# Second-layer constants laid out by the host and loaded in a few large transfers, in a two-layer attention kernel

## The chip, the cores and the metric

One Trainium2 chip, one NeuronCore. The metric is device time in microseconds (us) of one execution of the program, the median of several runs. The core's engines are TensorE (PE in the profile, with PEld for its weight loads), VectorE (DVE), ScalarE (ACT), GpSimd (POOL) and SyncE (SP), which here issues nearly all transfers. A name with a q behind it (SPq, ACTq) is the engine's own instruction queue, seen here when it issues a transfer.

## The reference, cut to what matters

Two layers over a batch of 16 sequences of 256 tokens with 256 features, all in float32. Layer 0 is one attention with 16 heads of width 64; layer 1 is a decoder block with 16 heads of width 16: self-attention, cross-attention to the context, and a two-layer perceptron, each followed by a residual and a layer norm.

```python
# layer 0: queries from x, keys and values from ctx
q, k, v = x @ Wq + bq, ctx @ Wk + bk, ctx @ Wv + bv          # 256 -> 16 x 64
x0 = layernorm(softmax(q k^T / 8, mask) v @ Wo + bo + x) * gamma + beta
# layer 1
x1 = layernorm(x0 + attention(x0, x0, x0, tgt_mask) @ o_w + o_b) * ln1_g + ln1_b      # q_w, k_w, v_w
x2 = layernorm(x1 + attention(x1, ctx, ctx) @ co_w + co_b) * ln2_g + ln2_b            # cq_w, ck_w, cv_w
x3 = layernorm(x2 + relu(x2 @ lin1_w + lin1_b) @ lin2_w + lin2_b) * ln3_g + ln3_b
```

The eight weights q, k, v, o, cq, ck, cv, co of layer 1 are 256 x 256 each (256 KB). Its biases have 256 values, lin1_b has 1024, and the norm gains and shifts (gamma, beta, ln1 to ln3) have 256 each.

## The kernel before

The instructions of each engine are written out by hand in one long program, without a loop on the chip. A software pipeline over batches has five streams: x (first projections of the next batch), a (layer 0's attention, stage A), b (self-attention, stage B), c (cross-attention, stage C) and m (perceptron). A `Body` is one turn of the pipeline, and `schedule` gives the order of its steps, which each engine walks through in that order, taking only its own part. The first body holds stream x alone, for batch 0; the second holds x for batch 1 and a for batch 0 (`body.present == {"x", "a"}`); the third adds b. The first two bodies and the start of the third fill the first 85 us.

A pair of heads goes through: scores on PE (L800, into `ps_s`), masking and row extreme on DVE (L1105), exponential on ACT (L930), reciprocal on DVE (L1115), normalizing on POOL (L1229), transposes on PE (L824, into `ps_t`), copies of these by DVE (L1136, first pair of a quad) and ACT (L940, second pair), and, once for two pairs, the weighing of the values on PE (L847, into `ps_av`), which ACT takes out (L951). Between these stand jobs, matmul groups with the weights: q, k, v (one quarter of layer 0's projection each), kc and vc (cross-attention's keys and values from the context), wo, and those of layer 1 (ks, qs, vs, os, qc, oc, h, y). A job's result lies in one of three `ps_g` banks and is taken out by the engine that `DVE_JOBS` or `ACT_JOBS` names.

Towards the end of the second body PE's order is: the jobs kc, v 3, vc; the transposes of pairs 5 and 6; the weighing of the third quad; the transposes of pair 7; the weighing of the fourth quad; wo; then q 0, k 0, q 1, k 1 of the next batch. For kc, DVE runs `split` (L1048 and L1053), which writes the keys as a high and a low part to `k_hl`.

Constants reach the chip as follows.

- SP first issues x, the context, layer 0's weights in quarters, the masks, `row_bo0` and Wo (L602 to L615).
- Then come 44 transfers for layer 1's constants: eight from DRAM to DRAM that sort four biases by elements of 4 bytes (L618); ten for the eight weights (L625, L627); fifteen that fill `col` tiles, with one value to a partition and column, by elements of 4 bytes (L630 to L641); eight norm rows and three bias rows, each read once for every one of the 128 partitions (L647, L649). The perceptron's weights follow (L650, L651), and after them SP's part of the bodies: batch 1's x and mask (L509, L511), the saving of kc's keys (L534) and of vc's values, batch 1's columns (L519, L522), and so on.
- ACT issues three column loads of layer 0's biases, of 1024 elements of 4 bytes each, before its first work (L889).
- Four weights (q, k, cq, ck) land in tiles that are not in use yet, and POOL copies them into channel order in 16 instructions (L1177) at step k 3 of the second body. PE's kc waits for the sorted `ck`.
- One semaphore, `small`, counts 29 of the transfers (`col`, norm and bias rows). DVE waits for all of them before the `split` of kc in batch 0:

```python
if isinstance(b, int) and b == 0:
    dve.wait_ge(w_in["small"], 16 * small)
```

- At the end of the second body DVE adds three bias rows to norm rows (`constants_of_layer1`, L990), and ACT and POOL wait for `small` too.

Of the kernel before, what the change touches and what calls it, by code (L numbers as in the profile page):

```python
# [1 line left out]

# [29 lines left out]


# [300 lines left out]
def program(nc, io):  # L334
    with ExitStack() as ctx:
# [3 lines left out]
        def sem(name):  # L339
# [4 lines left out]
        w1 = {n: sb("w_" + n, [P, DT, D]) for n in ("q", "k", "v", "o", "cq", "ck", "cv", "co")}  # L344
# [3 lines left out]
        col = {n: sb("col_" + n, [P, k]) for n, k in  # L348
               (("bq0", PAIRS), ("bk0", PAIRS), ("bv0", PAIRS), ("q", DT), ("k", DT), ("cq", DT),
                ("ck", DT), ("v", DT), ("cv", DT), ("l1", FF // P), ("g0", DT), ("b0", DT),  # L350
                ("g1", DT), ("b1", DT), ("g2", DT), ("b2", DT))}
        row = {n: sb("row_" + n, [P, D]) for n in
               ("bo0", "g0", "b0", "g1", "b1", "g2", "b2", "g3", "b3")}
# [39 lines left out]
        unsorted = {"q": v1["B"], "k": v1["C"], "cq": ctx1["B"], "ck": ctx1["C"]}  # L393
# [9 lines left out]
        w_in = {n: sem("w_in_" + n) for n in ("bias0", "bias_v", "bo0", "out0", "attn1", "mlp", "small", "mask")}  # L403
# [8 lines left out]
        w_sorted, bias_sorted = sem("w_sorted"), sem("bias_sorted")  # L412
# [4 lines left out]
        small = len(col) - 3 + 2 + len(row) - 1 + 3  # L417
# [38 lines left out]
        column = lambda n: io[n].rearrange("(k p) -> p k", p=P)  # L456

        sorted_bias = {n: nc.dram_tensor("bias_" + n, (DT, P), F32) for n in ("q", "k", "cq", "ck")}
# [44 lines left out]
        def _(sp):  # L503
# [112 lines left out]
            for n in sorted_bias:  # L616
                for k in range(DT):
                    sp.dma_start(sorted_bias[n][k].rearrange("(r c) -> r c", c=PAIRS),  # L618
                                 io[f"{L1}{n}_b"].rearrange("(k c r) -> k r c", c=PAIRS, r=DH1)[k],
                                 allow_slow_non_contiguous=True).then_inc(bias_sorted, 16)  # L620
            for n in w1:
                if n in ("o", "co"):
                    by_rows = io[f"{L1}{n}_w"].rearrange("(e g q) n -> e q g n", e=2, q=HALF)
                    for e in range(2):
                        sp.dma_start(w1[n][HALF * e:HALF * (e + 1), :, :], by_rows[e]).then_inc(w_in["attn1"], 16)  # L625
                else:
                    sp.dma_start(unsorted.get(n, w1[n])[:, :, :], wide(f"{L1}{n}_w")).then_inc(w_in["attn1"], 16)  # L627
            for n, src in (("g0", L0 + "gamma"), ("b0", L0 + "beta"), ("g1", L1 + "ln1_g"),
                           ("b1", L1 + "ln1_b"), ("g2", L1 + "ln2_g"), ("b2", L1 + "ln2_b")):
                sp.dma_start(col[n][:, :], column(src), allow_slow_non_contiguous=True  # L630
                             ).then_inc(w_in["small"], 16)
            sp.dma_start(col["l1"][:, :], column(L1 + "lin1_b"), allow_slow_non_contiguous=True
                         ).then_inc(w_in["small"], 16)
            for n in sorted_bias:
                sp.wait_ge(bias_sorted, 16 * DT * len(sorted_bias))
                sp.dma_start(col[n][:, :], sorted_bias[n].rearrange("k p -> p k"), allow_slow_non_contiguous=True
                             ).then_inc(w_in["small"], 16)
            for n in ("v", "cv"):
                by_rows = io[f"{L1}{n}_b"].rearrange("(e g q) -> e q g", e=2, q=HALF)
                for e in range(2):  # L640
                    sp.dma_start(col[n][HALF * e:HALF * (e + 1), :], by_rows[e], allow_slow_non_contiguous=True  # L641
                                 ).then_inc(w_in["small"], 16)
            for n, src in (("g0", L0 + "gamma"), ("b0", L0 + "beta"),
                           ("g1", L1 + "ln1_g"),
                           ("b1", L1 + "ln1_b"), ("g2", L1 + "ln2_g"), ("b2", L1 + "ln2_b"),
                           ("g3", L1 + "ln3_g"), ("b3", L1 + "ln3_b")):
                sp.dma_start(row[n][:, :], io[src].partition_broadcast(P)).then_inc(w_in["small"], 16)  # L647
            for n, src in (("o", L1 + "o_b"), ("co", L1 + "co_b"), ("l2", L1 + "lin2_b")):
                sp.dma_start(landing[n], io[src].partition_broadcast(P)).then_inc(w_in["small"], 16)  # L649
# [21 lines left out]
        def _(pe):  # L671
# [49 lines left out]
            def job(body, step):  # L721
# [18 lines left out]
                elif name == "kc":  # L740
                    if first:
                        pe.wait_ge(w_sorted, len(unsorted))
                    last = columns_out(ps, w1["ck"], 0, c_t)
                elif name == "vc":
                    if first:
                        pe.wait_ge(w_in["attn1"], 16 * (len(w1) + 2))
# [140 lines left out]
        def _(act):  # L887
            for n in ("bq", "bk", "bv"):
                act.dma_start(col[n + "0"][:, :], column(L0 + n), allow_slow_non_contiguous=True  # L889
                              ).then_inc(w_in["bias_v" if n == "bv" else "bias0"], 16)  # L890
# [51 lines left out]
            def evac_weighed(body, step):  # L942
                _, s, quad, _ = step
                b = body.batch(step)
                if s == "A":
                    act.wait_ge(weighed[s], count(b, QUADS, quad + 1))
                    if isinstance(b, int) and b == 0:
                        act.wait_ge(w_in["bias_v"], 16)
# [308 lines left out]
```

## Time and profile before

| | us |
|---|---|
| median of 3 runs | 1821.75 |
| their range | 1821.02 to 1824.36 |
| the profiled execution | 1826.15 |
| its span, first to last instruction | 1824.3 |

The mean granted TensorE clock of the profiled execution is 0.985 of full speed. The span is what the views of the trace cover; the difference of 1.85 us to the profiled execution's own time lies around it. The profiled execution is 4.4 us above the median of the runs.

### The profile page before, as it was taken

The numbers are of one execution on the slowest core, as the hardware profiler recorded it, in microseconds if no ns is written. First come the engines' busy times: TensorE is split into PE (matmuls) and PEld (weight loads), VectorE is DVE, ScalarE is ACT, GpSimd is POOL, SyncE is SP. The second block draws the span as 40 slices with busy tenths as digits, with TensorE's granted clock in tenths as the row PEclk, the third lists the DMA queues.
The fourth block names the chain that finished last, engine by engine and source line by source line (L and its number), as shares of the span: only waits on it lengthen the run. The fifth ranks groups of instructions, "written<-read, shape, count | busy, mean of one in ns | idle before, by whom it ended". The sixth has DMA issues, their size and how long they took to land.

```text
span 1824.3 us, 36986 instructions
## 1 busy us (share of the span) xinstructions
PE 1719.5 (94%) x11328; PEld 1287.7 (71%) x11328; DVE 1269.6 (70%) x4778; ACT 1190.3 (65%) x3985; POOL 990.9 (54%) x1030
## 2 busy tenths in 40 slices
PE   7999999999999999999999999999999999998887
PEld 5776677777777677777777777677777777776556
DVE  3465667786868668686776868678686867667763
ACT  3364766667676666767666676766667677566752
POOL 3252655657465464746556474555657565455742
PEclk9999999999999999999999999999999999998899
DMA  7432327585766758576585757658575766613010
GB/s 167 143 106 84 107 67 230 172 273 161 238 204 200 245 170 272 161 244 206 178 266 181 249 159 236 209 181 280 173 251 163 226 223 182 202 59 139 30 58 12
DMA packets 227521, 324.12 MB, mean 178 GB/s; under 512 B 31744, under 2 KB 196352, under 8 KB 219136
## 3 DMA queue, kind: packets, MB, share of 16 engines
q1 hardware_dynamic: 224208, 321.75, 55.5%
q8 instruction: 95, 1.56, 0.4%
q14 instruction: 98, 0.80, 0.2%
q10 hardware_dynamic: 3120, 0.01, 0.1%
HBM read 170.69 MB, written 151.00 MB: 176 GB/s over the span
## 4 chain that ended last, share of the span: by engine, by line
PE 77%; DVE 6%; DMA 5%; ACT 5%; SPq 5%; issue 2%; POOL 0%; POOLq 0%; DVEq 0%
PE ps_g L681 45%; PE ps_t L824 10%; PE ps_t L847 8%; PE ps_s L800 8%; ACT prob L930 3%; PE ps_av L800 3%; DMA prob_b<-p_kept 3%; PE ps_av L847 3%; DVE prob L1105 2%; DMA p_kept<-blocks 2%; SPq L593 1%; PE ps_g L687 1%; DVE res_ln L1081 1%; DVE prob_b L1136 1%; SPq L576 1%
## 5 line engine op out<-in xcount | busy, mean ns | idle before, releaser
L1229 POOL TENSOR_TENSOR prob<-prob,recip 128x512 f32<-128x512 f32 x768 | 788.4, 1049 | 670.5 <-DVE recip L1115 670.4
L930 ACT ACTIVATE prob<-prob,ext 128x256 f32<-128x256 f32 x1536 | 757.2, 499 | 11.7 <-DVE ext L1105 11.5
L940 ACT ACTIVATE prob_t<-ps_t 128x512 f32<-128x512 f32 x384 | 226.3, 594 | 398.1 <-PE ps_t L824 397.3
L824 PE MATMUL ps_t<-ident,prob 128*128 128x128 f32 x1920 | 304.6, 283 | 7.6 <-DVE prob_b L1136 5.4
L930 ACT ACTIVATION_READ_ACCUMULATOR prob<-prob,ext 128x1 f32 x1536 | 295.5, 192 | 0.0
L824 PEld LDWEIGHTS ps_t<-ident,prob 128*128 128x128 f32 x1920 | 216.9, 142 | 94.2 <-issue 51.6
L1105 DVE CUSTOM_DVE_ANT_0 prob<-ps_s,mask_a 128x256 f32<-128x256 f32 x392 | 145.3, 421 | 88.3 <-PE ps_s L800 70.6
L1127 DVE STREAM_TRANSPOSE blocks<-prob 128x512 f32<-128x512 f32 x288 | 183.9, 676 | 3.2 <-POOL prob L1229 2.3
L1105 DVE CUSTOM_DVE_ANT_0 prob<-ps_s,zero 128x256 f32<-128x256 f32 x392 | 144.4, 418 | 45.3 <-PE ps_av L800 37.3
L1105 DVE CUSTOM_DVE_ANT_0 prob<-ps_s,mask_b 128x256 f32<-128x256 f32 x368 | 135.9, 417 | 24.5 <-PE ps_s L800 14.8
L800 PE MATMUL ps_s<-k_ctx,q 64*128 64x256 f32 x784 | 144.8, 402 | 7.3 <-DVE ext L1105 3.0
L681 PE MATMUL ps_g<-wo,k_ctx 128*128 128x256 f32 x512 | 122.7, 396 | 22.6 <-ACT k_ctx L951 21.6
L681 PE MATMUL ps_g<-x_t,wq 128*128 128x256 f32 x512 | 124.3, 386 | 7.2 <-DMA wq<-L_xattn_Wq 7.2
L681 PEld LDWEIGHTS ps_g<-wo,k_ctx 128*128 128x128 f32 x512 | 98.4, 197 | 41.0 <-issue 26.1
L1105 DVE DVE_READ_ACCUMULATOR2_ANT ext<- 128x1 f32 x1536 | 126.5, 82 | 0.0
L681 PE MATMUL ps_g<-c_t,wk 128*128 128x256 f32 x512 | 126.0, 389 | 0.0
L681 PE MATMUL ps_g<-x_t,wl 128*128 128x256 f32 x512 | 123.1, 384 | 1.2 <-ACT x_t L909 1.2
L681 PE MATMUL ps_g<-wv,c_t 128*128 128x256 f32 x512 | 121.0, 379 | 0.0
L681 PE MATMUL ps_g<-wl,h_t 128*128 128x256 f32 x512 | 116.6, 382 | 2.0 <-issue 2.0
L800 PEld LDWEIGHTS ps_s<-k_ctx,q 64*128 64x128 f32 x784 | 87.5, 186 | 34.5 <-issue 30.7
L681 PEld LDWEIGHTS ps_g<-x_t,wq 128*128 128x128 f32 x512 | 94.9, 192 | 20.8 <-issue 7.9
L681 PEld LDWEIGHTS ps_g<-c_t,wk 128*128 128x128 f32 x512 | 93.6, 192 | 18.2 <-issue 4.3
(116 smaller groups left out, 2980.9 us busy)
## 6 DMA issues: line engine op xcount, KB each, us to landing
p_kept<-blocks SPq DMA_DIRECT2D x576, 128.0 KB, 2.4
prob_b<-p_kept SPq DMA_DIRECT2D x144, 512.0 KB, 3.4
k_parts_C<-k_hl SPq DMA_DIRECT2D x64, 256.0 KB, 3.1
k_parts_B<-k_hl SPq DMA_DIRECT2D x64, 256.0 KB, 3.1
q_parts_B<-q_hl SPq DMA_DIRECT2D x64, 256.0 KB, 3.5
k_B<-k_parts_B SPq DMA_DIRECT2D x16, 1024.0 KB, 7.6
q_B<-q_parts_B SPq DMA_DIRECT2D x16, 1024.0 KB, 7.7
q_parts_C<-k_hl SPq DMA_DIRECT2D x64, 256.0 KB, 4.7
```

The lines of the kernel that those rows point to most:

```text
L576: sp.dma_start(q_parts[s][:, part].rearrange("e r c t -> (r c) e t"), parts[:, part // 2]).then_inc(q_saved[s], 16)
L593: sp.dma_start(by_key[q], blocks[q * SLOT:(q + 1) * SLOT, :, :]).then_inc(spilled, 16)
L681: last = nc.tensor.matmul(out, lhs[i], rhs[i], start=i == 0, stop=i == n - 1)
L687: last = nc.tensor.transpose(ps[:, d, t * P:(t + 1) * P], src[:, t, d * P:(d + 1) * P], ident[:, :])
L800: last = nc.tensor.matmul(two(score_bank(body, step, e))[:, t, :], q[r, t * P:(t + 1) * P], k[r], start=True, stop=True)
L824: last = nc.tensor.transpose(two(ps_t[e])[:, kt, qt * P:(qt + 1) * P], src[:, e, qt, kt * P:(kt + 1) * P], ident[:, :])
L847: return nc.tensor.matmul(out, w, turned_pair, start=kt == 0, stop=kt == TT - 1, **tile)
L930: last = nc.scalar.activation(tile, tile, ACT.Exp, bias=ext[:, slot, e, t:t + 1], scale=-1.0, accum_out=sums[:, slot, e, t:t + 1])
L940: nc.scalar.activation(prob_t[:, e], two(ps_t[e]), ACT.Copy).then_inc(copied_second, 1)
L1105: last = nc.vector.tensor_tensor_reduce(out=prob[:, slot, e, t, :], in0=two(score_bank(body, step, e))[:, t, :], in1=mask, scale=-SCALE[s] ...
L1127: last = nc.vector.transpose(out[:, kt], src[:, kt])
L1229: nc.gpsimd.tensor_tensor(rows, rows, recip[:, slot, e].unsqueeze(2) .to_broadcast([P, TT, TOK]), ALU.mult).then_inc(normed[s], 1)
```

## The change

The host lays out layer 1's constants in the order in which the kernel keeps them, in four arrays:

- `cols1`: all 56 columns of all `col` tiles, layer 0's biases included, 224 bytes to a partition. ACT loads it in one transfer before its first work, in place of three.
- `weights1`: the eight weights, q, k, cq and ck already in channel order, 16 KB to a partition (2 MB).
- `rows1`: the eight norm rows, 8 KB, read for each of the 128 partitions (1 MB written).
- `bias_rows`: three bias rows, 3 KB, read for each partition (384 KB written).

SP issues the last three right after Wo, in place of 44 transfers, and then goes on as before. The tiles are now slices of `w_l1`, `columns` and `rows`. POOL's sort is gone. kc waits for `weights1` itself. The wait for `small` ahead of the `split` is gone, and ACT's two other waits with it; DVE waits for `rows1` and `bias_rows` only at the end of the second body. The arithmetic on the chip stays as it is.

```diff
-        w1 = {n: sb("w_" + n, [P, DT, D]) for n in ("q", "k", "v", "o", "cq", "ck", "cv", "co")}
+        w_l1 = sb("w_l1", [P, len(W1), DT, D])
+        w1 = {n: w_l1[:, i] for i, n in enumerate(W1)}
...
+        columns = sb("columns", [P, sum(COLS.values())])
+        first_col = dict(zip(COLS, itertools.accumulate(COLS.values(), initial=0)))
+        col = {n: columns[:, c:c + COLS[n]] for n, c in first_col.items()}
+        row_bo0, rows = sb("row_bo0", [P, D]), sb("rows", [P, len(ROWS), D])
...
             sp.dma_start(wo0[:, :, :], wide(L0 + "Wo")).then_inc(w_in["out0"], 16)
-            for n in sorted_bias:
-                for k in range(DT):
-                    sp.dma_start(sorted_bias[n][k].rearrange("(r c) -> r c", c=PAIRS),
...
-            for n in w1:
...
-            for n, src in (("o", L1 + "o_b"), ("co", L1 + "co_b"), ("l2", L1 + "lin2_b")):
-                sp.dma_start(landing[n], io[src].partition_broadcast(P)).then_inc(w_in["small"], 16)
+            sp.dma_start(w_l1[:, :, :, :].rearrange("p n d c -> p (n d c)"), io["weights1"]).then_inc(w_in["attn1"], 16)
+            sp.dma_start(rows[:, :, :].rearrange("p n c -> p (n c)"), io["rows1"].partition_broadcast(P)
+                         ).then_inc(w_in["rows"], 16)
+            sp.dma_start(h_t[:, DT:DT + 3, :].rearrange("p n c -> p (n c)"), io["bias_rows"].partition_broadcast(P)
+                         ).then_inc(w_in["rows"], 16)
             sp.dma_start(wl1[:, :, :], wide(L1 + "lin1_w")).then_inc(w_in["mlp"], 16)
...
                 elif name == "kc":
                     if first:
-                        pe.wait_ge(w_sorted, len(unsorted))
+                        pe.wait_ge(w_in["attn1"], 16)
...
         def _(act):
-            for n in ("bq", "bk", "bv"):
-                act.dma_start(col[n + "0"][:, :], column(L0 + n), allow_slow_non_contiguous=True
-                              ).then_inc(w_in["bias_v" if n == "bv" else "bias0"], 16)
-            act.wait_ge(w_in["bias0"], 32)
+            act.dma_start(columns[:, :], io["cols1"]).then_inc(w_in["cols"], 16)
+            act.wait_ge(w_in["cols"], 16)
...
             def constants_of_layer1():
-                dve.wait_ge(w_in["small"], 16 * small)
+                dve.wait_ge(w_in["rows"], 32)
...
-                if isinstance(b, int) and b == 0:
-                    dve.wait_ge(w_in["small"], 16 * small)
...
-            def sort_weights():
-
-                pool.wait_ge(w_in["attn1"], 16 * (len(w1) + 2))
-                for n, w in unsorted.items():
-                    for d in range(DT):
-                        for m in range(2):
-                            last = nc.gpsimd.tensor_copy(
```

## Rows read from the trace of the kernel before

**Rows 1.** The page: busy time by engine, and shares of the chain that ended last.

```profile
PE 1719.5 (94%) x11328; PEld 1287.7 (71%) x11328; DVE 1269.6 (70%) x4778; ACT 1190.3 (65%) x3985; POOL 990.9 (54%) x1030
...
PE 77%; DVE 6%; DMA 5%; ACT 5%; SPq 5%; issue 2%; POOL 0%; POOLq 0%; DVEq 0%
```

**Rows 2.** That chain in order of time, 0 to 200 us: start us, us, what.

```profile
23.98 6.07 SPq L627
...
51.63 7.87 DMA h_t<-L_xattn_lin_b
...
61.96 2.05 POOL prob L1229 x2
64.05 0.66 PE ps_t L824 x4
...
65.44 1.95 PE ps_av L847 x16
...
68.36 14.06 PE ps_g L681 x64
```

**Rows 3.** DMA queues, 0 to 8 us (q1 SP's, q10 ACT's): packets, MB, share of 16 engines.

```profile
q1 hardware_dynamic: 1481, 1.24, 49.2%
q10 hardware_dynamic: 2976, 0.01, 20.6%
```

**Rows 4.** Timeline, 0 to 17 us: start us, us, engine, line, operation [idle before <-releaser].

```profile
1.78 0.47 SPq L607 DMA_DIRECT2D wq<-L_xattn_Wq  x1
...
7.24 3.75 PE L681 MATMUL ps_g<-x_t,wq 128*128 128x256 f32 x8 [7.24 <-DMA wq<-L_xattn_Wq]
...
13.91 1.28 ACT L917 ACT_TABLE_LOAD   x1 [13.91 <-PE ps_g L681]
...
16.20 1.13 PE L800 MATMUL ps_s<-k_ctx,q 64*128 64x256 f32 x8 [0.64 <-ACT k_ctx L917]
```

**Rows 5.** Busy time by stretch: us, engines, then granted clock, DMA share, GB/s.

```profile
8.00:22.00 14.00, 13.36 (x56) 10.18 (x54) 4.65 (x19) 4.83 (x14) 1.29 (x1) 1.00 1.02 308
22.00:34.00 12.00, 10.19 (x61) 7.78 (x60) 6.69 (x25) 6.49 (x26) 6.12 (x6) 1.00 0.60 31
...
42.00:47.00 5.00, 4.02 (x22) 3.05 (x21) 0.96 (x2) 0.84 (x2) 4.33 (x13) 1.00 0.27 2
47.00:58.00 11.00, 10.30 (x66) 8.11 (x65) 4.38 (x20) 5.84 (x20) 5.22 (x8) 1.00 0.71 124
```

**Rows 6.** Timeline, 26 to 34 us.

```profile
26.72 1.89 PE L681 MATMUL ps_g<-c_t,wk 128*128 128x256 f32 x8
...
30.83 0.42 DVE L1105 CUSTOM_DVE_ANT_0 prob<-ps_s,mask_a 128x256 f32<-128x256 f32 x1 [3.62 <-remote]
...
31.64 0.84 ACT L917 ACTIVATE k_ctx<-ps_g,col_bk 128x256 f32<-128x256 f32 x2 [5.31 <-remote]
...
32.58 1.13 PE L800 MATMUL ps_s<-k_ctx,q 64*128 64x256 f32 x8 [1.81 <-ACT k_ctx L917]
```

**Rows 7.** DMA queues, 38 to 40 us: the instruction queue's packets.

```profile
q14 instruction: 2, 0.02, 2.9%
```

**Rows 8.** Timeline, 37 to 72 us: POOL's sort, and kc to the last weighing.

```profile
46.71 1.42 POOL L1177 COPY w_ck<-ctx_C 128x128 f32<-128x128 f32 x4
...
48.85 2.04 POOL L1229 TENSOR_TENSOR prob<-prob,recip 128x512 f32<-128x512 f32 x2 [0.72 <-DVE recip L1115]
...
52.85 1.89 PE L681 MATMUL ps_g<-c_t,w_ck 128*128 128x256 f32 x8
...
56.31 1.89 PE L681 MATMUL ps_g<-w_cv,c_t 128*128 128x256 f32 x8
...
59.60 0.69 DVE L1048 TENSOR_TENSOR k_hl<-ps_g,col_ck 128x512 fp32r<-128x512 f32 x1 [5.86 <-DMA h_t<-L_xattn_lin_b]
...
60.94 1.03 PE L847 MATMUL ps_av<-prob_t,v 128*64 128x256 f32 x8
...
64.75 0.60 ACT L940 ACTIVATE prob_t<-ps_t 128x512 f32<-128x512 f32 x1 [0.40 <-PE ps_t L824]
```

**Rows 9.** Timeline, 68 to 84 us: the next batch's first job, and the first reader of bias rows.

```profile
75.35 1.89 PE L681 MATMUL ps_g<-x_t,wq 128*128 128x256 f32 x8
...
81.33 1.08 DVE L990 TENSOR_TENSOR row_b<-row_b,h_t 128x256 f32<-128x256 f32 x3
```

More of the change, by code:

```diff
@@ L401, in program @@
         two = lambda t: t[:, :].rearrange("p (a n) -> p a n", a=2)
-        w_in = {n: sem("w_in_" + n) for n in ("bias0", "bias_v", "bo0", "out0", "attn1", "mlp", "small", "mask")}
+        w_in = {n: sem("w_in_" + n) for n in ("cols", "bo0", "out0", "attn1", "mlp", "rows", "mask")}
         w_in0 = {n: [sem(f"w_in_{n}0_{i}") for i in range(4)] for n in "qkv"}
@@ L628, in _ @@
[L628 to L647, printed above, removed]
@@ L1169, in _ @@
             pool.wait_ge(dve_const, 1)
-            def sort_weights():
-                pool.wait_ge(w_in["attn1"], 16 * (len(w1) + 2))
-                for n, w in unsorted.items():
-                    for d in range(DT):
-                        for m in range(2):
-                            last = nc.gpsimd.tensor_copy(
-                                w1[n][:, d, m * P:(m + 1) * P].rearrange("p (r c) -> p r c", r=DH1),
-                                w[:, d, m * P:(m + 1) * P].rearrange("p (c r) -> p r c", r=DH1))
-                    last.then_inc(w_sorted, 1)
             def job(body, step):
                 _, name, i, _ = step
-                if body.present == {"x", "a"} and (name, i) == ("k", 3):
-                    sort_weights()
                 if name not in LN_AFTER:
@@ L1236, in _, with laid_out @@
                 if body.present == {"x", "a"}:
-                    pool.wait_ge(w_in["small"], 16 * small)
+                    pool.wait_ge(w_in["rows"], 32)
                     pool.wait_ge(dve_const, 2)
 _OUT = (BATCH, TOK, D)
+def laid_out(inputs):
+    given = {n: np.asarray(a) for n, a in inputs.items()}
+    L0, L1 = "L0_xattn_", "L1_xattn_"
+    by_row = lambda b: b.reshape(-1, P).T
+    by_channel = lambda w: np.swapaxes(w.reshape(*w.shape[:-1], DT, PAIRS, DH1), -1, -2).reshape(w.shape)
+    by_half = lambda w: np.swapaxes(w.reshape(2, DT, HALF, *w.shape[1:]), 0, 1).reshape(w.shape)
+    norms = {"g0": L0 + "gamma", "b0": L0 + "beta", **{
+        f"{k}{i}": f"{L1}ln{i}_{k}" for i in (1, 2, 3) for k in "gb"}}
+    weights = {n: given[f"{L1}{n}_w"] for n in W1}
+    weights.update({n: by_channel(weights[n]) for n in ("q", "k", "cq", "ck")})
+    weights.update({n: by_half(weights[n]) for n in ("o", "co")})
+    cols = {n + "0": given[L0 + n] for n in ("bq", "bk", "bv")}
+    cols.update({n: by_channel(given[f"{L1}{n}_b"]) for n in ("q", "k", "cq", "ck")})
+    cols.update({n: by_half(given[f"{L1}{n}_b"]) for n in ("v", "cv")})
+    cols.update({"l1": given[L1 + "lin1_b"], **{n: given[norms[n]] for n in norms if n[1] != "3"}})
+    arrays = {n: given[n] for n in ("x", "mask_BxSxS2_bf0", "mask_SxS_ik1", L0 + "Wq", L0 + "Wk", L0 + "Wv",
+                                    L0 + "Wo", L0 + "bo", L1 + "lin1_w", L1 + "lin2_w")}
+    arrays["x_cols"] = np.swapaxes(given["x"], 1, 2)
+    arrays["ctx_cols"] = np.swapaxes(given["ctx_1024"], 1, 2)
+    arrays["cols1"] = np.concatenate([by_row(cols[n]) for n in COLS], axis=1)
+    arrays["weights1"] = np.stack([np.swapaxes(weights[n].reshape(DT, P, D), 0, 1) for n in W1], axis=1).reshape(P, -1)
+    arrays["rows1"] = np.concatenate([given[norms[n]] for n in ROWS])
+    arrays["bias_rows"] = np.concatenate([given[f"{L1}{n}_b"] for n in ("o", "co", "lin2")])
+    return {n: np.ascontiguousarray(a) for n, a in arrays.items()}
 def kernel(**inputs):
```

36 lines of the change are left out of this document (9 added, 27 removed).

## The prediction

> **What bounds the kernel now.** I read the page first, for the bound over the whole run. PE is busy for 1719.5 of 1824.3 us, and the chain that ended last lies on PE for 77% [rows 1]. No stretch after the start depends on layer 1's loads, so the change can only shift the moment from which PE runs on at its own pace. The question is how much earlier PE gets there, and that moment has to be found.
>
> The chain in order of time gives it. For its first 60 us the chain is not on PE: it runs through SP's queue, issue after issue, with one of 6.07 us at 23.98, ends in the landing of the last bias row (51.63, 7.87 us) and goes on over DVE, POOL's normalizing of pair 7 at 61.96 and its transposes at 64.05 to the weighing at 65.44 and to wo at 68.36, from where PE runs for 14.06 us without a break [rows 2]. So the 5% of the chain that SPq holds [rows 1] is exactly what the change removes. It would be a mistake to book those 5%, some 90 us, or even 50 us, as gain: PE worked for most of that time beside the loads. In the stretches from 8 to 58 us that rows 5 shows, PE is busy for 37.9 of 42 us (13.36 + 10.19 + 4.02 + 10.30). What can be won is only what PE itself stood still for, before 68.36. I looked for these pauses in the timeline and found three that hang on the loads: the start, one at 31 to 32.6 us, and one just before 65.44.
>
> **The start.** PE's first matmul begins at 7.24, released by the landing of the first quarter of Wq, which SP issued at 1.78 [rows 4]. Until 8 us ACT's queue moves 0.01 MB in 2976 packets, which hold 20.6% of the sixteen DMA engines' time: 0.206 x 8 = 1.65 us of all engines [rows 3]. These are the three column loads by elements of 4 bytes. The one transfer in their place has a row for each of 128 partitions; at the same time per packet that is 128/2976 x 1.65 = 0.07 us. As x, the context and Wq go through the same engines, they gain 1.58 us if all of it lay ahead of Wq's landing. Lower bound: nothing, if Wq's time is latency. Upper bound: of the 5.46 us from Wq's issue to the first matmul, other transfers on SP's own queue keep a part in any case; I let at most 2.5 us go, a little under half. Most packets lie before 7.24, so I take the near value, **1.6 us**. What follows is a chain from PE to ACT's table load (13.91) to the first scores (16.20) [rows 4], which moves with it.
>
> **The pause at 31 us.** DVE stands still for 3.62 us in the middle of a pair and ACT for 5.31 us, both put down to "remote", a release that the trace doesn't show; PE had long finished the scores and ended job k 2 at 28.61 (26.72 + 1.89), yet ACT took it out only at 31.64, and PE lost 1.81 us [rows 6]. No wait in the program explains it. What stands out beside it is the DMA side: from 22 to 34 us the engines are 60% busy but move 31 GB/s, where they moved 308 GB/s just before [rows 5], with the eight sorts by elements of 4 bytes ahead in the queue and SP stuck for 6.07 us [rows 2]. The next instruction packets of the queue q14 come at 38 to 40 us, two at once [rows 7]. My reading: DVE and ACT crossed into instructions or releases that had to come through these clogged engines. The change takes the sorts away, so I let the pause go. Lower bound 0, if the cause is another. Upper bound 2.2 us: PE's 1.81 us and, as DVE is then not behind, some 0.4 us that I estimate for the next scores. I take **1.8 us**.
>
> Two rules of the Trainium skill speak against this term. *Runtime: NRT & Kernel Launch*, section Instruction fetch mechanics, says that each engine's instructions are refilled in blocks by a DMA queue of its own and that crossing a block is mostly hidden; by that rule the pause is no fetch, nothing in this change removes it, and the sum below would lose 1.8 us. *DMA: Bandwidth & Descriptors*, section Queues, rings and completion order, says that a DMA engine changes between queues only after a whole packet; by that rule rows of 16 KB would hold a refill up longer than rows of 1 KB, and the pause could stay. The trace has 5.31 us of an idle ACT, which is not hidden, but does not name the cause; the first rival below is the case in which they are right.
>
> **The tail of the second body.** DVE idles 5.86 us at kc's split, until 59.60, for the last bias row, while PE had kc ready at 54.74 (52.85 + 1.89) [rows 8]. Queued behind it on DVE are v 3 and the reciprocal of pair 7; POOL's normalizing of pair 7 (61.96 to 64.01) waits for that, and PE's last transposes (64.05) for POOL [rows 2]. Without the wait the split starts at about 54.8, v 3 at 56.5, and POOL has pair 7 done by 59.5. But PE doesn't gain these 5 us: it is busy with v 3, vc (56.31) and transposes anyway, and ends the third weighing at 61.97 (60.94 + 1.03) [rows 8]. From there to the fourth weighing it needs three groups of transposes of 0.66 us (1.98) [rows 2], the last copy by ACT of 0.60 us [rows 8] and the handing over, 0.1 us: 2.7 us, where it took 65.44 - 61.97 = 3.47. That is **0.8 us**. Bounds: 0, if copies by DVE are as late as POOL was, and 1.5 us, if all but the transposes goes.
>
> **What costs or brings nothing, with its cover.** POOL's sort is 16 instructions in four groups of about 1.4 us, 5.7 us in all; it ends at 48.13, and POOL then still idles 0.72 us for a reciprocal [rows 8], so it was not in the way. SP's 44 issues become 3; all their other readers come later: the bias rows' first reader is at 81.33 and the next batch's first matmul at 75.35, without a wait [rows 9]. The three broadcasts carry as many bytes as the eleven did (1.44 MB); even at the 124 GB/s of the stretch in which those ran [rows 5] they take 11.6 us. If that cover went, DVE would wait at 81.33, ahead of the masking for the next batch. Tiles, shapes and instructions of the compute engines stay.
>
> **The sum.** 1.6 + 1.8 + 0.8 = 4.2 us. The profiled execution would go from 1826.15 to 1821.95; it lies 4.4 us above the median of the runs, and I let that distance stand: 1821.75 - 4.2 = **1817.6 us**, 0.23% less. What moves PE at 68.36 moves the end by as much, since no step after it is tied to a fixed time. About 0.2% (3.6 us) is what a measurement of this kernel can tell from no change, so the forecast lies just past that line.
>
> **The rivals.**
>
> - *The pause at 31 us stays* or moves elsewhere. For it: its cause isn't in the trace, and in the change SP's queue is full of large transfers just then. Against it: no other such pause stands in the trace, though transfers run throughout. 1.6 + 0.8 = 2.4 us: 1819.4. Chance 0.27.
> - *Nothing arrives.* The start is bound by latency, and the tail by DVE's copies; only some tenths remain: 1821.2. For it: PE's other pauses before 68 us hang on DVE and ACT, not on loads. Chance 0.10.
> - *More than these three.* DVE and ACT, no longer behind, also close pauses that I count as the schedule's own. In the rows' 42 us PE's idle time is 4.1 us, and 2.3 of it is not booked above; with the upper bounds (2.5 + 2.2 + 1.5) the gain is 6 to 7 us: 1815. Chance 0.10.
> - *Slower: kc waits for the one big transfer.* Its turn comes when the first layer's loads are through, at 22 - 1.6 = 20.4 us, and PE reaches kc at 52.85 - 3.4 = 49.4. So 2.10 MB have 29 us; it decides from a rate under 72 GB/s on. At the 31 GB/s of 22 to 34 us [rows 5] it would take 68 us, kc would start 39 us late, and the time be 1821.75 - 3.4 + 39 = 1857. For it: these very weights were in the queue then, and SP's issue of 6.07 us is one of them [rows 2]. Against it: just before, the same engines moved 308 GB/s, and the rows are 16 times as long. Chance 0.08.
>
> The forecast keeps 0.45. **Faster** by over 0.2% (under 1818.1): three quarters of the forecast's 0.45, the 0.10 of more, and 0.05 of the first rival's upper end, 0.49. **Within 0.2%**: the rest of the forecast (0.11), the first rival (0.22) and the second (0.10), 0.43. **Slower**: 0.08. The range goes from 1814.8 (nearly all upper bounds) to 1821.5 (nothing but some tenths); outside it lie the slower rival and the edges of two others.
>
> **What would show it.** Start: PE's first matmul at 5.4 to 5.9 us, ACT's queue with some 128 packets. Pause: no "remote" release on DVE or ACT, and the fifth pair's scores at 29 to 30 us. Stretch 22 to 34: hundreds of GB/s. Tail: split right after kc; fourth weighing at 61.2, wo at 64.2 in place of 68.36. It is wrong if wo starts after 65.5, if kc waits for a DMA, or if PE's lead at wo is lost again by the end.

## The result, and the profile after

The changed kernel takes 1814.09 us (median of 14 runs, 1805.2 to 1823.87); the kernel before took 1822.58 us beside it (14 runs, 1818.75 to 1830.11). The ratio is 0.9951 with a 95% interval from 0.9932 to 0.997, that is 0.0049 x 1822.58 = 8.9 us less, with the interval from 5.5 to 12.4. The forecast was 4.2 us less, 1817.6 in a range from 1814.8 to 1821.5: right in sign, but half of what came, and the measured time lies below the range. One figure on record above is wrong: `small` counts 26 transfers (fifteen columns, eight norm rows, three bias rows), not 29. One of the twelve executions of run e5 below took 2455.7 us at a granted clock of 0.654 and is left out of its ratio and averages as disturbed.

The profiled execution of the changed kernel took 1820.59 us with a span of 1818.4. Its page, busy time and shares of the chain that ended last:

```profile
PE 1714.5 (94%) x11328; PEld 1284.8 (71%) x11328; DVE 1270.7 (70%) x4778; ACT 1190.7 (65%) x3985; POOL 985.4 (54%) x1014
...
PE 77%; DMA 7%; DVE 6%; ACT 5%; SPq 3%; issue 2%; POOL 0%; POOLq 0%; DVEq 0%; ACTq 0%
```

Its timeline, at the places that the forecast named:

```profile
5.78 3.75 PE L654 MATMUL ps_g<-x_t,wq 128*128 128x256 f32 x8 [5.78 <-DMA wq<-L_xattn_Wq]
...
14.30 1.14 PE L773 MATMUL ps_s<-k_ctx,q 64*128 64x256 f32 x8 [0.64 <-ACT k_ctx L888]
...
28.81 1.14 PE L773 MATMUL ps_s<-k_ctx,q 64*128 64x256 f32 x8
...
49.11 1.89 PE L654 MATMUL ps_g<-c_t,w_l 128*128 128x256 f32 x8
...
51.04 0.69 DVE L1014 TENSOR_TENSOR k_hl<-ps_g,columns 128x512 fp32r<-128x512 f32 x1 [1.04 <-PE ps_g L654]
...
61.05 1.08 PE L820 MATMUL ps_av<-prob_b,v 128*64 128x256 f32 x8 [0.73 <-issue]
...
63.97 7.14 PE L654 MATMUL ps_g<-wo,k_ctx 128*128 128x256 f32 x32 [0.98 <-issue]
...
76.94 1.08 DVE L958 TENSOR_TENSOR rows<-rows,h_t 128x256 f32<-128x256 f32 x3
```

Two of its stretches (busy time of PE, PEld, DVE, ACT and POOL, then granted clock, DMA share, GB/s), and ACT's queue over the whole run:

```profile
22.00:34.00 12.00, 11.08 (x71) 8.44 (x71) 7.73 (x34) 8.12 (x31) 6.64 (x7) 1.00 1.00 381
...
57.00:68.00 11.00, 8.85 (x59) 6.68 (x56) 0.77 (x2) 2.87 (x6) 0.00 (x0) 1.00 0.21 61
```

```profile
q10 hardware_dynamic: 144, 0.03, 0.0%
```

Between these two profiled executions the forecast is right within some tenths of a us. PE's first matmul starts at 5.78, forecast 5.4 to 5.9 [rows 4]. The fifth pair's scores are at 28.81, forecast 29 to 30 (14.51 behind the first pair's at 14.30), without a "remote" release anywhere [rows 6]. The 31 GB/s of 22 to 34 us became 381 [rows 5]. The split follows 0.04 us behind the end of kc (49.11 + 1.89 = 51.00), the fourth weighing is at 61.05 (forecast 61.2) and wo at 63.97 (forecast 64.2), 4.39 us earlier than before [rows 2, 8]. kc waits for no DMA, so the slower rival didn't come about; DVE comes to the bias rows at 76.94 and doesn't wait. One reading of the page was wrong: the 5% of the chain on SPq were not "exactly what the change removes", since 3% are still there. And yet the two sets of runs lie 8.9 us apart. What the pair of profiles doesn't show is what the experiments looked for.

### The profile page after: what moved, and what is told of

Same layout as the page of the kernel before. It is cut to its first block, busy times and chain, and to the rows that moved or that the text cites. A ratio compares the mean times of both kernels' runs of the same rounds, so it can differ in the third digit from the quotient of the medians.

```text
span 1818.4 us, 36921 instructions
## 1 busy us (share of the span) xinstructions
PE 1714.5 (94%) x11328; PEld 1284.8 (71%) x11328; DVE 1270.7 (70%) x4778; ACT 1190.7 (65%) x3985; POOL 985.4 (54%) x1014
## 4 chain that ended last, share of the span: by engine, by line
PE 77%; DMA 7%; DVE 6%; ACT 5%; SPq 3%; issue 2%; POOL 0%; POOLq 0%; DVEq 0%; ACTq 0%
PE ps_g L654 45%; PE ps_t L797 10%; PE ps_s L773 8%; PE ps_t L820 8%; DMA prob_b<-p_kept 4%; ACT prob L901 3%; DMA p_kept<-blocks 3%; PE ps_av L773 3%; PE ps_av L820 3%; DVE prob L1071 2%; SPq L595 1%; SPq L578 1%; PE ps_g L660 1%; DVE prob_b L1102 1%; DVE blocks L1093 1%
## 5 line engine op out<-in xcount | busy, mean ns | idle before, releaser
L654 PEld LDWEIGHTS ps_g<-wl,h_t 128*128 128x128 f32 x512 | 96.2, 192 | 14.9 <-issue 2.7
```

Source lines behind the costliest of these rows:

```text
L654: last = nc.tensor.matmul(out, lhs[i], rhs[i], start=i == 0, stop=i == n - 1)
```

## The experiments

Ahead of the first four runs there were two theories. **Chance:** the granted clock falls here and there later in the run, and what goes beyond 4.2 us is that. **Placement:** the constants as slices of a few tiles, or the changed program, make some engine faster. The third came from the traces of e1 and e3 and was on record ahead of e5. **The wait:** the profile of before doesn't stand for all executions. In others the pause at 31 us costs little, PE is at kc early, and the wait for the last bias row at kc's split makes it stand still for much longer than the 0.8 us booked.

The table gives the starts, from the timelines, of PE's first matmul, of kc, of DVE's split of kc, of wo, and of a mark M: the transposes that follow a v job of the next batch at about 183 to 195 us (in the kernel before at 189.00, L824). It is the same instruction in all of them. Ratios are to the kernel before, run beside each; the starts are of one profiled execution each. Two such executions of the changed kernel (changed, e2) lie 0.61 us apart at wo, so a difference of that size between two traces says little.

| kernel | ratio, 95% | first | kc | split | wo | M |
|---|---|---|---|---|---|---|
| before | 1 | 7.24 | 52.85 | 59.60 | 68.36 | 189.00 |
| changed | 0.9951, 0.9932 to 0.997 | 5.78 | 49.11 | 51.04 | 63.97 | 182.99 |
| e1, before again | 0.9997, 0.997 to 1.0024 | 7.08 | 49.84 | 60.99 | 71.95 | 194.32 |
| e2, changed again | 0.9952, 0.9932 to 0.9971 | 5.79 | 48.50 | 50.43 | 63.36 | 182.36 |
| e3, before in new tiles | 0.9984, 0.9956 to 1.0012 | 7.35 | 50.98 | 61.05 | 72.00 | 194.90 |
| e4, changed, start held | 0.9966, 0.9944 to 0.9988 | 10.86 | 53.98 | 55.91 | 68.84 | 187.84 |
| e5, before, narrow wait | 0.9973, 0.9942 to 1.0004 | 7.05 | 56.42 | 58.35 | 71.28 | 190.28 |
| e6, changed, split held | 0.9994, 0.997 to 1.0019 | 5.97 | 48.29 | 59.83 | 70.79 | 189.79 |
| e7, changed, sorts | one run | 5.62 | 48.79 | 50.72 | 63.65 | 182.66 |
| e8, changed, element columns | one run | 6.85 | 50.10 | 52.03 | 64.96 | 183.96 |
| e9, changed, eight weights | 0.9942, 0.9917 to 0.9968 | 5.55 | 48.39 | 50.32 | 63.25 | 182.28 |
| e10, sorts, eight weights | 0.9947, 0.9923 to 0.9972 | 6.00 | 48.53 | 50.47 | 63.40 | 182.42 |
| e11, changed, Wq first | 0.9929, 0.9902 to 0.9956 | 4.82 | 47.93 | 49.86 | 62.80 | 181.82 |
| e12, all early traffic | 0.9969, 0.9947 to 0.9992 | 6.86 | 56.81 | 58.74 | 71.67 | 190.68 |
| e13, e5 again | 0.9979, 0.9957 to 1.0 | 7.05 | 50.16 | 52.16 | 65.09 | 184.67 |
| e14, columns and sorts | 0.9958, 0.9927 to 0.9988 | 6.70 | 49.08 | 51.01 | 63.95 | 182.94 |
| e15, e12 again | 0.9977, 0.9951 to 1.0004 | 6.84 | 49.60 | 51.53 | 64.47 | 183.47 |

### Both kernels a second time, and the tiles (e1, e2, e3)

e1 and e2 are the two kernels unchanged. e3 keeps all 44 transfers and puts them into the new tiles:

```diff
-        w1 = {n: sb("w_" + n, [P, DT, D]) for n in ("q", "k", "v", "o", "cq", "ck", "cv", "co")}
+        w_l1 = sb("w_l1", [P, len(W1), DT, D])
+        w1 = {n: w_l1[:, i] for i, n in enumerate(W1)}
```

> The kernel before, unchanged, against itself. It tells how far two sets of runs of one program lie apart, and gives the granted clock of each run. Theory A (the gain beyond the 4.4 us by which wo starts earlier is chance, in how many stretches run at the low clock): ratio 1.000, and the sets differ by up to 2 or 3 us. Theory B (the tiles or the program of the changed kernel let the pipeline itself run faster): ratio 1.000 too, but with sets that differ by less than 1 us.

> The changed kernel, unchanged. Wo starts at 64.0 us again in every theory, 4.4 us before the 68.4 of the kernel before. Theory A (the rest was chance): a ratio near 0.9976, 4.4 us less. Theory B (the pipeline runs faster): 0.995 again, 9 us less, and from wo to the end some 4 us less than before.

> The kernel before with all its transfers, sorts and waits, but its weights, columns and rows as slices of the three large tiles of the changed kernel. Wo starts at 68.4 us as before. Theory A (chance): ratio 1.000. Theory B (the place of the constants in SBUF makes the pipeline faster): 0.998, 4 us less, all of it after wo.

The ratios repeat, so the 8.9 us are no accident of one set. e3's ratio alone (0.9984, an interval that holds both 1.000 and the 0.998 of the placement theory) doesn't decide. Its trace speaks against placement: it is like that of e1, and from wo to M it needs 122.90 us, e1 122.37. The trace of e1 shows what the profile of before had hidden. Its timeline from kc to wo:

```profile
49.84 1.89 PE L681 MATMUL ps_g<-c_t,w_ck 128*128 128x256 f32 x8
...
60.99 0.69 DVE L1048 TENSOR_TENSOR k_hl<-ps_g,col_ck 128x512 fp32r<-128x512 f32 x1 [10.26 <-DMA h_t<-L_xattn_lin_b]
...
64.45 2.11 PE L824 MATMUL ps_t<-ident,prob 128*128 128x128 f32 x8 [4.91 <-DVE prob_b L1136]
...
67.30 1.98 PE L847 MATMUL ps_av<-prob_b,v 128*64 128x256 f32 x8 [0.73 <-issue]
...
71.95 1.62 PE L681 MATMUL ps_g<-wo,k_ctx 128*128 128x256 f32 x3 [0.98 <-issue]
```

PE reaches kc 3.0 us earlier than in the profile of before, but the last bias row lands no earlier, so DVE stands for 10.26 us where it stood for 5.86 [rows 8], and PE itself, which waits for DVE's copy, for 4.91 us (3.83 in e3). The eight matmuls of the fourth weighing then take 1.98 us, as against 1.08 in the changed kernel. The granted clock is behind that. The stretch from 62 to 73 us in e1, and in the profile of before:

```profile
62.00:73.00 11.00, 6.84 (x27) 4.24 (x28) 2.45 (x6) 2.03 (x4) 2.04 (x2) 0.51 0.88 303
```

```profile
62.00:73.00 11.00, 8.45 (x50) 6.54 (x51) 1.15 (x2) 2.87 (x6) 2.00 (x2) 1.00 0.76 257
```

After PE's standstill the clock is granted at 0.51, so almost throughout at 1.2 GHz, and in e3 at 0.55; the profile of before, where PE came to kc late and stood only shortly, has 1.00 there. The Trainium skill, *TensorE: Matmul & The Clock Gate*, section HAM oscillation, tells of the same pattern, a wait for a DMA after which the next matmuls run cold; e1 and e3 agree, at 0.51 and 0.55. From kc to wo the three traces of the old program need 15.51, 22.11 and 21.02 us, and the changed kernel 14.86 (63.97 - 49.11). So the wait was worth 0.65 us in the execution that the forecast read, and 7.25 and 6.16 us in the two others. But those two took 1834.3 and 1831.49 us, where the medians of e1 and e3 are 1827.06 and 1822.2, and have the lowest mean granted clock of their sets, 0.981 and 0.982. Three traces don't tell how many executions stand still like this.

### A late start without the wait (e4)

POOL works for 8.9 us on a tile that nothing reads, and PE's first matmul waits for it:

```diff
+            pe.wait_ge(held_back, 9)
...
+            nc.gpsimd.memset(blocks[:, 0:2, :], 1.0).then_inc(held_back, 1)
+            for g in range(1, 9):
+                pool.wait_ge(held_back, g)
+                nc.gpsimd.tensor_tensor(blocks[:, 0:2, :], blocks[:, 0:2, :], blocks[:, 0:2, :], ALU.mult
+                                        ).then_inc(held_back, 1)
```

> The changed kernel with PE held at the start until GpSimd has written a free tile nine times, some 9 to 10 us in place of 5.8; transfers go ahead as they are. PE's start is then 3.5 to 4.5 us later, and so is wo, if what PE does up to wo sets it. Theory A: 1.000 against the kernel before, within 0.1%. Theory B (a faster pipeline): 0.9975, as the pipeline's gain of some 4 us stays.

wo starts at 68.84, later than in the profile of before, yet kc's split is not late and the clock doesn't fall, and the kernel is still faster than before. Of the 5.1 us at the start, 4.87 us are left at wo and 4.85 at M; the ratio gave back 0.0015, 2.7 us, with an interval of some 5 us to either side. At M, then, a shift of the start goes through where nothing covers it. The 1.000 that the chance theory expected lies outside the interval, so a late wo alone doesn't undo the gain; the 0.9975 of placement lies inside it.

### The wait taken away alone, and put back alone (e5, e13, e6)

e5 is the kernel before, whose split waits for the column tiles and no longer for the norm and bias rows; e13 is the same kernel again.

```diff
-                             ).then_inc(w_in["small"], 16)
+                             ).then_inc(w_in["cols"], 16)
...
-                    dve.wait_ge(w_in["small"], 16 * small)
+                    dve.wait_ge(w_in["cols"], 16 * n_cols)
```

> The kernel before with one wait narrowed: kc's split waits for the column tiles alone, on a semaphore of their own, and no longer for the norm and bias rows; all transfers, sorts and their order stay. Theory C (in the kernel before the landing of the last bias row alone sets when wo starts, the pauses ahead of it are covered by it, and PE's standstill there brings the clock down): wo starts at 64.5 to 66 us, no stretch at the low clock between 55 and 75 us, mean granted clock over the runs near 0.988, and 0.996 of the time before. The sum of the prediction, in which this wait is worth 0.8 us: 0.9996. Theory B (tiles or program make the pipeline faster): 0.999 to 1.000, clock near 0.9855 as before.

> The kernel before whose split waits only for the column tiles, a second time, for a sharper interval and a second trace of the pause. If the late wait holds most of the gain: split right after kc, no fall of the granted clock at 62 to 73 us, a time 5 to 8 us under the kernel before, ratio 0.9955 to 0.997, with an interval that leaves out 1. If the wait needs the rest of the change beside it: ratio 0.999 to 1.001. For the pause: if it belongs to the kernel before's program and not to a single execution, it stands in this trace too, with the fifth pair's scores more than 14.6 us behind the first.

e6 is the changed kernel, whose split waits for a chain of POOL instructions that ends about when the last bias row used to land:

```diff
+                if isinstance(b, int) and b == 0 and name == "kc":
+                    dve.wait_ge(held_back, 10)
...
+                if body.present == {"x", "a"} and name == "kc":
+                    nc.gpsimd.memset(blocks[:, 0:2, :], 1.0).then_inc(held_back, 1)
+                    for g in range(1, 10):
+                        pool.wait_ge(held_back, g)
```

> The changed kernel with kc's split held until GpSimd has written a free tile ten times after normalizing pair 6, which ends at about 60.5 us, where the last bias row landed in the kernel before; all transfers stay as changed. Theory C: PE stands still for 4 to 5 us before the last transposes, the clock falls behind it, wo starts at 68 us, or at 72 where the clock fell, the mean granted clock goes back towards 0.9855, and the time to 0.9995 of the kernel before. The sum of the prediction: less than 5 us of standstill and nothing more, 0.9975. Theory B: 0.9975 too, clock near 0.988.

e6 settles the theory of the wait. With all the new transfers and the new tiles in place, one late release gives the gain back: 0.9994 (0.997 to 1.0019), with wo at 70.79 and M 6.8 us behind the changed kernel. Its timeline and its stretch from 62 to 73 us look like those of e1:

```profile
59.83 0.69 DVE L1017 TENSOR_TENSOR k_hl<-ps_g,columns 128x512 fp32r<-128x512 f32 x1 [10.65 <-POOL blocks L1146]
...
63.29 2.11 PE L798 MATMUL ps_t<-ident,prob 128*128 128x128 f32 x8 [5.30 <-DVE prob_b L1105]
```

```profile
62.00:73.00 11.00, 8.00 (x34) 5.33 (x35) 1.28 (x4) 2.03 (x4) 2.04 (x2) 0.62 0.52 168
```

e5 and e13 give the other half of the answer, and here the theory of the wait was too simple: without the wait the split comes right behind kc and the clock stays at 1.00 from 62 to 73 us, but the ratios are 0.9973 and 0.9979, half of the gain. Both intervals reach 1.0, and both ratios miss what was expected (0.996, and 0.9955 to 0.997); together they leave out 1. e5's split and its stretch from 62 to 73 us:

```profile
58.35 0.69 DVE L1049 TENSOR_TENSOR k_hl<-ps_g,col_ck 128x512 fp32r<-128x512 f32 x1 [1.04 <-PE ps_g L681]
```

```profile
62.00:73.00 11.00, 8.46 (x62) 5.98 (x61) 1.38 (x2) 4.25 (x9) 0.96 (x1) 1.00 0.92 321
```

Its timeline also says where the rest went; the pause of [rows 6] is there, and longer:

```profile
28.39 0.42 DVE L1106 CUSTOM_DVE_ANT_0 prob<-ps_s,mask_a 128x256 f32<-128x256 f32 x1 [2.54 <-remote]
...
33.23 0.84 ACT L917 ACTIVATE k_ctx<-ps_g,col_bk 128x256 f32<-128x256 f32 x2 [7.01 <-remote]
...
33.33 0.69 DVE L1019 COPY v<-ps_g 128x512 f32<-128x512 f32 x1 [2.79 <-remote]
```

kc comes at 56.42 here, and wo at 71.28 in place of the 64.5 to 66 expected. With the wait in place, the split at some 60 us would have hidden most of that delay; without it, it goes through to wo. e13's profiled execution had a milder pause (3.09 us of DVE at 35.43), wo at 65.09 and 1813.06 us, the fastest of its twelve; their median is 1820.95. Its kc stands 0.38 us for POOL's sort, which the forecast booked at nothing.

The mean granted clock of an execution is known for the others too, not only for the profiled ones, and it splits the kernels by this one release. With kc's split held late it averages 0.9852 in e1, 0.9862 in e3, 0.9852 in e6 and 0.9855 over the 122 executions of the kernel before that ran beside e1 to e15. With the split right behind kc it averages between 0.9872 (e10, e13) and 0.9886 (changed) in all eleven sets of more than one execution.

### What makes the pause (e7 to e10, e12, e14, e15)

Seven runs put parts of the old traffic ahead of 31 us back into the changed kernel, where no wait covers a pause. e7 has the eight sorts in DRAM back:

```diff
+            for n in sorted_bias:
+                for k in range(DT):
+                    sp.dma_start(sorted_bias[n][k].rearrange("(r c) -> r c", c=PAIRS),
+                                 io[f"{L1}{n}_b"].rearrange("(k c r) -> k r c", c=PAIRS, r=DH1)[k],
+                                 allow_slow_non_contiguous=True).then_inc(bias_sorted, 16)
```

e8 has layer 0's bias columns by elements of 4 bytes back on ACT's queue:

```diff
-            act.dma_start(columns[:, :], io["cols1"]).then_inc(w_in["cols"], 16)
+            for n in ("bq", "bk", "bv"):
+                act.dma_start(col[n + "0"], io[L0 + n].rearrange("(k p) -> p k", p=P), allow_slow_non_contiguous=True
+                              ).then_inc(w_in["cols"], 16)
```

e9 has the weights in eight transfers with rows of 1 KB:

```diff
-            sp.dma_start(w_l1[:, :, :, :].rearrange("p n d c -> p (n d c)"), io["weights1"]).then_inc(w_in["attn1"], 16)
+            for n in W1:
+                sp.dma_start(w1[n], wide("w1_" + n)).then_inc(w_in["attn1"], 16)
```

e10 joins the edits of e7 and e9, e14 those of e7 and e8, and e12 and e15 (one kernel, run twice) all three.

> The changed kernel with the eight sorts from DRAM to DRAM put back ahead of the big weight transfer, their results unused. If the sorts made the pause at 31 us (a step of the prediction): DVE or ACT stand still for 2 us or more, released by nothing that the trace shows, between 24 and 34 us, and the traffic from 22 to 34 us falls below 100 GB/s. If not: no such release, and the fifth pair's scores 14.5 us after the first's, as in the changed kernel.

> The changed kernel with the three column loads of 1024 elements of 4 bytes put back on ACT's queue ahead of the rest of the columns. If they delayed the start (a step of the prediction): PE's first matmul at 7.1 to 7.3 us in place of 5.8, and wo at 64.8 to 65.5, as no wait covers it here. If the start hangs on latency alone: 5.8 and 64.0.

> The changed kernel with layer 1's weights loaded by eight transfers of 256 KB with rows of 1 KB, in place of one of 2 MB with rows of 16 KB; no sorts in DRAM. If the pause at 31 us hangs on the weights' small rows alone: a "remote" release on DVE or ACT between 22 and 34 us, and the fifth pair's scores more than 15 us behind the first ones (14.51 in the changed kernel). If it needs the sorts, or both: no such release, 14.5 us, wo at 63.9 to 64.2. In both cases nothing waits for kc's weights, the granted clock from 57 to 68 us is 1.00, and the time is that of the changed kernel, about 9 us under the kernel before (ratio 0.995), less up to 2 us if the pause comes.

> The changed kernel with the eight transfers from DRAM to DRAM by elements of 4 bytes back ahead of the weights, and the weights in eight transfers with rows of 1 KB. Sorts alone gave no pause. If sorts and small rows together make the pause at 31 us: a "remote" release on DVE and ACT, the fifth pair's scores 15 to 18 us behind the first, wo 0.6 to 3.6 us later than 63.97. As the wait for the bias rows at kc's split is gone here, this delay isn't covered and goes through to the end: the time 1 to 4 us over that of the run with the eight transfers alone. If neither is the cause: 14.5 us, wo at 64, and the same time as that run; the cause then stays open.

> The changed kernel with all that the kernel before had on the DMA engines before 31 us: layer 0's bias columns by elements of 4 bytes on ACT's queue, the eight sorts in DRAM, and the weights in eight transfers with rows of 1 KB. If this traffic together makes the pause at 31 us: a "remote" release on DVE or ACT between 22 and 34 us and the fifth pair's scores 15 to 18 us behind the first, and since no wait for bias rows covers it here, wo later than 64.96 (what the element columns alone gave) by up to 3.6 us. If the pause hangs on something other than the traffic ahead of it: 14.5 us and wo at 65.0, a time 1 to 2 us over the changed kernel's.

> The changed kernel with layer 0's bias columns by elements of 4 bytes on ACT's queue and the eight sorts in DRAM back, but the weights in one transfer with rows of 16 KB. If the transfers by elements, on two queues, make the pause and the weights' rows have no part in it: a "remote" release on DVE or ACT before 40 us, PE standing still for more than 0.5 us behind it, and a time like that of the run with all of the early traffic (ratio near 0.997). If the small rows are needed as the third: no such release, wo at 65.0, ratio 0.994 to 0.996.

> The changed kernel with all of the early traffic once more. If this traffic is the cause of the pause: again a "remote" release on DVE or ACT before 40 us, of 2 to 7 us, wo between 65 and 72 us, ratio 0.996 to 0.998, and with the first run of it an interval that lies above that of the changed kernel. If the pause was one execution's accident: no such release, wo at 65.0, ratio 0.994 to 0.996.

The sorts do hold the DMA engines up. e7's stretch from 22 to 34 us:

```profile
22.00:34.00 12.00, 11.06 (x73) 8.37 (x73) 7.69 (x34) 8.28 (x29) 6.30 (x7) 1.00 0.67 31
```

But at the same 31 GB/s PE is busy for 11.06 us, as in the changed kernel, and there is no "remote" release: the sorts alone don't make the pause. Nor do the columns alone (e8), the small rows alone (e9), or the sorts with either of the two (e10, e14), in one trace each. All three together do, in both runs. Columns and small rows without the sorts were not run. The timeline of e12, and then of e15:

```profile
34.64 0.69 DVE L997 COPY v<-ps_g 128x512 f32<-128x512 f32 x1 [7.15 <-remote]
34.88 0.60 ACT L922 ACTIVATE prob_t<-ps_t 128x512 f32<-128x512 f32 x1 [4.51 <-remote]
...
36.08 1.09 PE L805 MATMUL ps_t<-ident,prob 128*128 128x128 f32 x4 [4.73 <-DVE prob_b L1113]
```

```profile
35.54 0.42 DVE L1082 CUSTOM_DVE_ANT_0 prob<-ps_s,mask_a 128x256 f32<-128x256 f32 x1 [3.22 <-remote]
```

In e12 PE stands for 4.73 us and the clock falls behind that (0.74 from 34 to 47 us): wo is at 71.67, against 64.96 with the columns alone. In e15 the pause falls where PE has other work and costs little: wo is at 64.47, ahead of the 65 to 72 expected. So over all traces: such a pause in the five of the old program (before, e1, e3, e5, e13) and in the two with all of its early traffic, in none of the ten others, and of a cost that changes from execution to execution. e12 and e15 give 0.9969 and 0.9977 where e9 and e10 gave 0.9942 and 0.9947: 0.0029, or 5.2 us, of which the later start is about 1. The uncertainty is some 4.5 us, and e14, with the later start and no pause, has 0.9958, only 2.7 us from e12 and e15. So that the pause occurs with all three kinds of traffic is read from traces; its cost in time is only roughly known. It was expected that e12 and e15 together would lie above the changed kernel's interval, and they don't.

How three kinds of traffic stop DVE or ACT is not shown, nor that it is the traffic and not another trait of these programs. The late instruction packets, which I had in mind, are not the link. In all seven traces with a pause the last stop ends between 29.75 and 36.74 us, and no instruction packet comes from the start to 37.4 us; the first comes at 37.70 to 39.17. And in e7 they come as late, the first at 37.54 and queue q14's two at 37.93 and 38.58, without a pause. To that extent the rule that the forecast weighed, the Trainium skill's *Runtime: NRT & Kernel Launch*, section Instruction fetch mechanics (crossing a block is mostly hidden), agrees with e7. The Trainium skill's other rule, *DMA: Bandwidth & Descriptors*, section Queues, rings and completion order (a DMA engine changes queues only after a whole packet), by which long rows could have kept the pause, did not decide: the changed kernel with rows of 16 KB has none.

### Wq ahead of the context (e11)

```diff
-            sp.dma_start(c_t[:, :, :], c_cols[:, 0]).then_inc(c_cols_in, 16)
...
+                        sp.dma_start(c_t[:, :, :], c_cols[:, 0]).then_inc(c_cols_in, 16)
```

> The changed kernel with SP issuing the first quarter of Wq ahead of the context, which goes behind it. By the term of the start (PE's first matmul waits for bytes ahead of Wq in the queue): first matmul at about 5.0 in place of 5.78 us, wo at 63.2 in place of 63.97, some 0.7 us less in the end, too little to be told from the changed kernel. If Wq's landing is latency: 5.7 to 5.8 us. If the keys, which need the context, become the late ones: the first matmul at 5.0, but the first scores still at 14.3 and wo at 64.

```profile
4.82 3.75 PE L655 MATMUL ps_g<-x_t,wq 128*128 128x256 f32 x8 [4.82 <-DMA wq<-L_xattn_Wq]
```

The first matmul starts 0.96 us earlier, wo 1.17, M 1.17 (against e2, wo and M 0.56 and 0.54). So the start does hang on the bytes ahead of Wq, as e8 shows from the other side: with the element columns back, the first matmul is at 6.85 (+1.07; 7.1 to 7.3 was expected), wo +0.99. With 0.9929 e11 is the fastest of the runs, but its interval (to 0.9956) takes in the changed kernel's ratio; as a better version it isn't proved.

## Why the prediction was right in sign and too small

**The tail of the second body** is the term that was mis-sized: 0.8 us, with bounds of 0 and 1.5. In the execution read it was right (0.65 us from kc to wo). It was no property of the kernel, though, so that the forecast fitted the profiled pair to some tenths was partly luck. The sentence "PE doesn't gain these 5 us: it is busy with v 3, vc (56.31) and transposes anyway" [rows 8] was true because the pause at 31 us had made PE late for kc; on the two other traces PE ran out of work, stood for 4.91 and 3.83 us, and lost the clock. Over the three traces the wait cost (0.65 + 7.25 + 6.16) / 3 = 4.7 us, but two of these lie well above their medians, and that this mean fits is partly luck too. The better measure are the runs without the wait but with all the early traffic: e5, e13, e12 and e15 average 0.9975, 0.0025 x 1822 = 4.6 us, with an uncertainty of about 0.0013 (half intervals of 0.0021 to 0.0031 for four sets). No term of the sum was for the clock.

**The pause at 31 us** was booked as 1.8 us on top of the wait. In the kernel before the two are not additive: the split there came at 59.60, 60.99 and 61.05, whether kc came at 52.85, 49.84 or 50.98, so what the pause cost ahead of it the wait hid. As a gain it exists only because the wait goes as well, and then it looks larger than booked (some 4 us by difference, see below). The step's mechanism is borne out in part. That the early traffic makes the pause fits e12 and e15. That the sorts alone make it, on which "the change takes the sorts away" rested, is not so: e7 has them and no pause, and in the runs no one kind is enough. Instruction packets did come late behind the sorts, the first at 37.54 us in e7 and at 27.05 in the changed kernel, but in every trace with a pause it is over before the first one comes. How it comes about stays open.

**The start** was sized about right: 1.46 us between the profiles, 1.07 and 0.99 in e8, forecast 1.6. It too was covered by the wait in the old program, whose split came at about 60 us in any case.

**Together.** The changed kernel and e2, e9 and e10 average 0.9948, so beyond the 4.6 us of the wait, 0.0027 x 1822 = 4.9 us come from the early traffic, with an uncertainty of some 3 us: about 1 from the start and the rest, some 4 by difference, argued to be the pause. e6 gives the cross-check: the early traffic cleared but the wait kept wins nothing that can be measured (0.9994). The mark M agrees: 192.7 on average over the old program with its wait (before, e1, e3), 187.3 with the wait gone alone (e5, e13, e12, e15), 182.5 with both gone (changed, e2, e7, e9, e10). That is 5.5 and 4.7 us, though the four traces in the middle run from 183.47 to 190.68.

"No step after it is tied to a fixed time" held: between the two profiles the lead is 6.0 us at M and still 5.9 at the end of the span (1824.3 - 1818.4). That these two agree is partly luck, since from M to the end the 17 traces need between 1626.5 (e13) and 1638.4 us (e9), with mean granted clocks of 0.989 and 0.984. And 1.6 us of it arise only behind wo, which the forecast didn't have: from wo to M the three traces of the old program need 120.64, 122.37 and 122.90 us and the changed kernel 119.02. The profile of before, 74 to 80 us after wo:

```profile
142.36:148.36 6.00, 5.56 (x34) 3.35 (x33) 2.91 (x12) 4.75 (x17) 4.02 (x5) 0.72 0.14 59
```

The clock falls there in all three, and in none of the traces of e4, e5, e6, e12 and e13, although PE was busy for 4.33 of 6 us just ahead of it in the profile of before and in e4, e5, e6 and e12 alike. Why only those three lose it is not settled.

**The rivals.** "More than these three" named the right time, 1815, with a chance of 0.10, but as upper bounds of the same three terms, not as a wait that other executions feel more than the one profiled. "Nothing arrives", "the pause stays" and the slower rival didn't happen.

**What the forecast could have seen.** Two numbers stood in its own rows. DVE waited until 59.60 for a landing whose time PE doesn't set, while PE was 1.8 us late from a pause of unknown cause [rows 6, 8]. Had I asked what the wait costs if the pause isn't there, the answer was PE's standstill of several us.

## What to carry to other kernels

A profile is one execution. Where a delay of unknown cause lies ahead of a wait on something else, such as a landing DMA, work out the wait's price with the delay and without it: the two cover each other, and each looks cheap only while the other is there. And when a wait leaves TensorE without work for several us, book the granted clock behind it as well as the standstill: from the fourth weighing to wo, e1 took 4.65 us at the low clock where the changed kernel took 2.92.

## What was unexpected in the hardware

Where three kinds of small-grained traffic come together, none of which does it alone in one trace each, DVE, ACT or both stop for 2 to 7 us, until a release that the profile calls "remote" (5 of 5 traces of the old program, 2 of 2 with the three put back, 0 of 10 otherwise). Eight sorts of 4-byte elements in DRAM hold the DMA engines to 31 GB/s over the 12 us from 22 to 34 us (e7), where the changed kernel moves 381; the first instruction packet after the start comes at 37.54 us there, in the changed kernel at 27.05.
